# Order of the layer norm, the GELUs and the output products in the feed-forward stages of a GNN kernel

## The diff under test

TensorE transposes the norm of group g+1 ahead of the output products of group g instead of behind them. The wait for the first link of that norm's chain goes, since the transposes wait for the end of it. ScalarE takes the deviation of group g+1 between GELU 1 and GELU 2 of group g instead of behind GELU 3. VectorE's program stays.

```diff
@@ TensorE, turn(g) of the feed-forward stage
                     hidden(g, 2, 3)
+                    if not last:
+                        normed(g + 1)
                     wait(pe, s, "gelu", (g + 1) * (FF // P))
                     if last:
                         wait(pe, s, "tail", (g - 1) * TAIL[f"e{l}"] + 1)
-                    else:
-                        wait(pe, s, "steps", (g + 1) * CHAIN[f"e{l}"] + 1)
                     products(Rt[1], [((lambda j, c=c: HT[:, c, j * P:(j + 1) * P]), WF2[:, c, :])
                                      for c in range(FF // P)], s["o2"])
-                    if not last:
-                        normed(g + 1)
@@ ScalarE, turn(g) of the feed-forward stage
                     if not last:
                         copied(T1, R[0], s, "at", "atc", g + 1)
-                    gelu(g, 0, 1, 2, 3)
+                    gelu(g, 0, 1)
                     if not last:
                         deviation(s, (g + 1) * (1 + l) - l)
+                    gelu(g, 2, 3)
                     if not last:
                         copied(T7, R[0], s, "xt", "xtc", g + 1, **norm2)
                     if l == 1:
```

## What the kernel has to compute

```python
for l in range(L):                      # L = 2, n = 6250, D = 128, FF = 512
    ...
    aggr = jax.ops.segment_sum(msg, dst, num_segments=n)
    x = x + (aggr @ Wo[l] + bo[l])
    h = jax.nn.gelu(_layernorm(x, ln2_g[l], ln2_b[l]) @ W1[l] + b1[l], approximate=False)
    x = x + (h @ W2[l] + b2[l])
```

## Where the time went without the edit

| | |
|---|---|
| time, median of 3 | 6819.85 us (6817.19 to 6822.87) |
| profiled execution, its own time | 6822.87 us |
| its span | 6821.1 us |
| TensorE busy, whole span | 5330.0 us (78%) |
| VectorE, ScalarE busy | 4417.1 us (65%), 2947.5 us (43%) |
| stage e0, first to last GELU | about 3746.5 to 3862.3 us, TensorE busy 100.78 us, granted clock 0.99 |
| stage e1, first to last GELU | about 5152.5 to 5303.0 us, TensorE busy 114.28 us, granted clock 0.91 |
| one turn, e0: aggregate transposes start | 3801.01, then 3819.39 us: 18.38 us |
| one turn, e1: aggregate transposes start | 5217.70, then 5241.49 us: 23.79 us |
| a deviation, ScalarE | 0.30 us |
| projection (14 matmul pieces) and second hidden pair, e0 | 1.73 and 3.17 us |
| the same, e1 | 2.34 and 4.38 us |

### One profiled run, no edit

One profiled execution on the slowest core, in us unless ns is written; L12 is line 12 of the kernel. 1 busy time (PEld: TensorE's weight loads), 2 busy tenths in 40 slices (PEclk: granted clock), 3 DMA queues, 4 the chain that ended last, 5 costly groups with the idle time before them and its releaser, 6 DMA issues.

```text
span 6821.1 us, 123603 instructions
## 1 busy us (share of the span) xinstructions
PE 5330.0 (78%) x28313; PEld 3580.4 (52%) x28314; DVE 4417.1 (65%) x13076; ACT 2947.5 (43%) x5602; POOL 3074.8 (45%) x3096
## 2 busy tenths in 40 slices
PE   6987995777877656666676767776767999999998
PEld 3443443666666545555554556655655444444433
DVE  8999997788787468888886578888886111000000
ACT  1552551777777325666665335555553000000000
POOL 2763772777777006777774027777770000000000
PEclk9999996999999868999997878888888999999999
DMA  1000001555555306777776026666671677777799
GB/s 24 0 3 1 0 0 56 180 181 181 179 180 176 63 30 194 222 222 224 225 221 153 10 91 202 206 206 204 206 185 45 246 288 286 273 285 289 305 424 384
DMA packets 464533, 1168.30 MB, mean 171 GB/s; under 512 B 112062, under 2 KB 175102, under 8 KB 432156
## 3 DMA queue, kind: packets, MB, share of 16 engines
q1 hardware_dynamic: 337228, 892.75, 35.3%
q0 software_dynamic: 124928, 273.12, 16.2%
q10 hardware_dynamic: 2256, 0.89, 0.1%
HBM read 759.86 MB, written 405.30 MB: 171 GB/s over the span
## 4 chain that ended last, share of the span: by engine, by line
PE 41%; DVE 30%; issue 13%; DMA 6%; DVEq 5%; ACT 3%; POOL 1%; ACTq 0%; SPq 0%; POOLq 0%
PE PS L1085 17%; PE PS L787 6%; DVE ACC L1747 5%; DMA ACC<-adj 3%; DVE SCR L1800 3%; PE PS L811 3%; DVE SCR L1785 3%; PE PS L896 2%; PE PS L916 2%; DVE Q L1541 2%; PE PS L914 2%; PE PS L918 2%; DVE ITEM L1755 2%; PE PS L926 2%; DVE Q L1539 2%
## 5 line engine op out<-in xcount | busy, mean ns | idle before, releaser
L720 POOL DMA_INDIRECT ACC<-tab_kv,STAGE x1664 | 1639.7, 985 | 1231.9 <-DMA STAGE<-IDX 703.2
L926 PE MATMUL PS<-ITEM 128*128 128x512 f16 x1456 | 596.3, 410 | 581.6 <-ACT PS L1244 579.9
L1244 ACT ACTIVATE PS<-PS,X 128x512 f32<-128x512 f32 x1456 | 964.4, 662 | 180.4 <-PE PS L926 120.9
L720 POOL DMA_INDIRECT SCR<-tab_h,STAGE x832 | 806.9, 970 | 317.7 <-issue 195.7
L1747 DVE TENSOR_TENSOR ACC<-ACC,PS 128x137 f32 (+1 forms) x2288 | 749.1, 327 | 210.5 <-PE PS L918 75.3
L1085 PE MATMUL PS<-ACC,Q 128*128 128x512 f32 (+3 forms) x2548 | 840.9, 574 | 46.5 <-DMA ACC<-adj 35.8
L896 PE MATMUL PS<-Q,SCR 128*128 x4992 | 744.3, 296 | 91.2 <-issue 90.2
L787 PE MATMUL PS<-Q 128*128 128x416 f16 x4160 | 757.0, 340 | 61.2 <-DVE Q L1541 61.2
L896 PEld LDWEIGHTS PS<-Q,SCR 128*128 128x128 f32 x4992 | 691.1, 207 | 206.4 <-issue 183.2
L681 POOL DMA_INDIRECT placed<-ACC,X x576 | 606.2, 1052 | 410.1 <-DVE X L1518 221.5
L914 PE MATMUL PS<-SCR 128*128 128x137 f32 x3328 | 571.1, 321 | 189.9 <-DVE ACC L1747 189.9
(11 more groups left out here) (297 smaller groups left out, 7519.8 us busy)
## 6 DMA issues: line engine op xcount, KB each, us to landing
ACC<-adj SPq DMA_DIRECT2D x252, 1792.0 KB, 6.8
adj<-X SPq DMA_DIRECT2D x936, 256.0 KB
adj<-ITEM SPq DMA_DIRECT2D x520, 256.0 KB
ACC<-tab_kv,STAGE POOLq DMA_INDIRECT x1664
SCR<-tab_h,STAGE POOLq DMA_INDIRECT x832
tab_kv<-SCR SPq DMA_DIRECT2D x14, 896.0 KB, 4.1
ACC<-adj SPq DMA_DIRECT2D x21, 448.0 KB, 3.9
placed<-ACC,X POOLq DMA_INDIRECT x576, 2.3
```

The costliest lines, as they stand in the source:

```text
L720: nc.gpsimd.indirect_dma_start(G[:, q, j, 0:w], None, table, bass.IndirectOffsetOnAxis(STAGE[:, u, q * S4 + j:q * S4 + j + 1], 0))\
L926: nc.tensor.matmul(CLASS_SUM[k % 2], OHS1[:, k % ring, :], OHD[:, k % ring, :], start=False, stop=True, skip_group_check=True).then_inc(ad ...
L1244: nc.scalar.activation(CLASS_SUM[(k + 1) % 2], CLASS_SUM[k % 2], ACT.Copy, scale=KEEP[:, bass.ds(i, 1)])\
```

## Measured

The kernel now needs 0.6% more time.

The kernel after takes 6860.7 us (median of 4 runs, 6857.8 to 6868.34) against 6818.7 us (4 runs, 6817.19 to 6822.87) for the kernel before: 42 us slower, a ratio of 1.006 with a 95% interval of 1.0049 to 1.0073. Timed again later beside the last experiment, it took 6857.65 us against 6815.48 us, again 42 us.

What follows compares the result with a forecast made beforehand. TensorE was taken to bound the feed-forward stages, with a longer vector-engine chain in layer 1. Longer turns (19 us) plus most of the clock loss (17 us) gave 6856 us, range 6834 to 6870.

Steps and rivals of the forecast that it cites:

- VectorE's variances come too late to put the norm ahead of the products: Variances end 10.25 us into a layer 0 turn and 14.75 us into a layer 1 turn; the products must follow.
- turns of 20.4 and 24.95 us without the new clock loss, a loss of 19 us: Layer 0 turns grow from 18.38 us, layer 1 turns from 23.79; six of each lose 19 us, giving 6839 us.
- the GELU chain (deviation, 1.28 us of table load, two GELUs) ends the wait for the products: After the variances: deviation 0.3 us, table reload 1.28, two GELUs 1.91, and only then the output products, 6.51 us.
- 1.8 us of clock loss for every gap: Output products behind each new TensorE gap slow by 1.8 us in 12 turns, 21 us; 17 us of it expected.
- the strongest way to a faster kernel: In layer 0, 2.5 us of waits removed per turn outweigh the rest: 6810 us; chance of faster 0.03.

Runs made afterwards that it cites:

- the last experiment: The kernel after with 13 matmuls, whose products nobody reads, in TensorE's idle stretch ahead of the norm's transposes: 6837.49 us, ratio 1.0033 to the kernel before.

## Looking back

### Why the prediction was right, and which of its terms were off

**The cause.** The change makes TensorE wait for the next group's layer norm before it may start the output products of the current one, and that costs twice, about 20 us of the 42 each time. One half is a longer turn: an idle stretch of about 4.2 us takes the place of two waits of 1.17 and 1.36 us, and that stays when the clock is kept up. The other half is TensorE's half clock behind that idle stretch. Both were separated by filling the stretch with 13 matmuls whose results nobody reads, which are over when the norm is ready: the kernel took 6815.5 us before the change, 6857.7 after, and 6837.5 with the stretch filled, so 22 us stay and 20 go.

The profiles agree to within 3 us. Four turns of each layer's stage took 73.51 and 94.95 us before, 88.05 and 107.70 after, and 80.62 and 100.68 with the stretch filled; scaled to six turns, 1.5 x (7.11 + 5.73) = 19 us stay and 1.5 x (7.43 + 7.02) = 22 us go. With the turns of a second profile of the kernel after (87.80 and 106.24 us) 19 us go. The stages taken whole (112.12 and 139.21 us before, 132.22 and 158.30 after, 123.14 and 148.58 filled) give 20 and 19 us.

**Said: VectorE's variances come too late to put the norm ahead of the products.** Right. They end 10.2 us into a turn of the first layer in both kernels, 1.7 us behind the last hidden product. What was left of the norm (deviation, 1.88 us of scaling, transposes) used to run under 6.5 us of products; now TensorE stands idle for 4.23 us.

**Said: turns of 20.4 and 24.95 us without the new clock loss, a loss of 19 us.** Measured with the stretch filled: 20.16 and 25.17 us, 19 us. The single turns were off by 0.2 us each way, and the sum fits so closely because the two errors cancel, which was luck. In the second layer the variances did not end 14.75 us into the turn, as taken from before the change, but after 14.9 to 15.5 us with the stretch filled. ScalarE's own GELU and the transposes end within 0.2 us of each other at full clock, so a reckoning from either chain gives nearly this length.

**Said: the GELU chain (deviation, 1.28 us of table load, two GELUs) ends the wait for the products.** This step missed in most turns of the kernel as it is. In nine of its twelve gaps the transposes run at half clock at least in part; in a turn of the first layer they take 1.75 us instead of 0.93, and the products start right behind them at 3812.91, 0.53 us after GELU 3 has ended at 3812.38. In the other three, all in the second layer, the transposes take 0.98 us and GELU 3 does end last (5199.89, products at 5199.95), and so it does with the stretch filled (3792.22, products at 3792.27).

The Trainium skill, page "ScalarE: Activation LUTs", section "What ACT_TABLE_LOAD costs", gives about 1283 ns for the load and a drain of about 1380 ns beside it. The trace agrees with the first, 1.28 us, and shows nothing of the second here: the square root ends at 3809.16, the load starts at 3809.18 and the GELU behind it at 3810.47, 1.29 us later.

**Said: 1.8 us of clock loss for every gap, of which "most", 17 of 21 us, would come.** The mechanism was right and the term was a little small: 20 us by the kernel times, 19 to 22 by the profiles, so nearly all of it came. The price had been read from the second layer before the change, where a projection with the hidden pair behind a gap of 3.37 us took 6.7 us instead of 4.9. Added up over the twelve new gaps of one profile, the products took 15.9 us longer than with the stretch filled (7.0 to 8.6 us each instead of 6.52), and they began 3.9 us later behind the start of the transposes: 1.7 us a gap. So a part of the loss fell on the transposes, which the prediction's term left out.

The Trainium skill, page "TensorE: Matmul & The Clock Gate", section "Part 1: The HAM clock gate", says that the throttled clock is the default state and that activity releases it. The trace agrees: the stretches after the gap run at 0.50 (1.2 GHz) and come back to 0.95 over the last 4.31 us of the products, and with useless matmuls in the gap they run at 1.00 (2.4 GHz) though the norm is ready at the same time.

**Said, as the strongest way to a faster kernel: the waits that vanish (the 1.17 us for GELU 3 and the 1.36 us for the aggregate) outweigh the rest, 6810 us.** They do vanish, but one wait of 4.23 us in the first layer, and of 3.15 to 4.44 us in the second, takes their place. With TensorE's order alone changed the kernel was 49 us slower, and with ScalarE's alone 71 us, so neither half hides a gain.

Left open: what the reload of the GELU table costs by itself. With the stretch filled, the transposes end at 3792.19 and the products start at 3792.27, so without the reload the products could start only some 0.1 to 0.2 us earlier; this is an estimate from that one turn and was not tried.

### What to carry to other kernels

When work of the next group is pulled ahead of a long run of matmuls, ask when its last input is ready, not how much it helps its consumers: a norm whose latency was hidden under 6.5 us of products here left TensorE idle for 4.2 us ahead of them, and the two waits that this removed gave back 2.5 us. Price a new TensorE gap twice, once for the time it stands and once for the clock behind it; the new gaps of 3.2 to 4.4 us here cost another 1.7 us each, on average, in slow transposes and products. A few useless matmuls in the gap are a quick test of how much of a loss is the clock, if they are sized by a measured duration and end before the wait does: 13 of them took 3.06 us and fitted, 26 took 5.97 us and held the transposes back by 1.4 us.

### What the runs showed of the hardware that was not expected

- Before the change, behind a gap of 3.37 us, TensorE ran about 1 us more at full clock (granted 1.00, then 0.57 and 0.50 over the next two microseconds) and then slowed. Behind most of the new gaps of 4.23 us the clock was already at 0.50 for the first transpose (granted clock 0.91 over the idle stretch itself).
- How long the clock stayed down varied from turn to turn with the same gap: in the first layer the products behind gaps of 4.11 to 4.23 us took 7.04, 8.34, 7.46, 8.56, 7.71 and 7.10 us. Turns next to each other so differ by over 1 us (22.68 and 21.46 us), and one turn alone is a poor measure.
- A gap does not always bring the slow clock. In the second layer after the change the projection behind an equal gap of 3.56 us took 1.80 us in two turns and 2.73 and 3.3 us in others. In the second profile of the kernel after, one of the twelve new gaps, the shortest with 2.99 us, was followed by products at full speed:

```profile
5215.35 1.80 PE L811 MATMUL PS<-WL,SCR 128*128 128x128 f32 x14 [3.57 <-ACT SCR L1175]
```

```profile
5285.50 0.98 PE L803 MATMUL PS<-IDENT,SCR 128*128 128x128 f32 x7 [2.99 <-DVE SCR L1677]
5286.56 6.52 PE L811 MATMUL PS<-WF,SCR 128*128 128x128 f32 x56
```
